# Latent attention and routed experts on one core: where the split q and k are stored, and which queue loads their stacks

## The chip, the cores and the metric

The kernel runs on one core of one Trainium2 chip. The metric is device time in microseconds (us) of one execution of the whole program: the median of the runs. Engines are named as the profile names them: PE is TensorE (PEld its weight loads), DVE VectorE, ACT ScalarE, POOL GpSimd, SP SyncE; SPq is SP's queue of transfer issues.

## The reference, cut to what matters

Input: `x` of 16 sequences of 512 tokens of 128 values.

```python
Q = (x @ Wq.T).reshape(b, t, h, d)                       # 16 heads of 8
latent_k, latent_v = x @ Wk_down.T, x @ Wv_down.T        # 64 latent values
q_lat  = einsum('bthd,hdl->bthl', Q, q_to_latent)
logits = einsum('bthl,bsl->bhts', q_lat, latent_k) / sqrt(64)   # causal
attn   = softmax(where(causal, logits, -1e30))
heads  = einsum('bhtl,hld->bthd', attn @ latent_v, v_up)
x = layernorm(x + heads.reshape(b, t, 128) @ Wout.T)
# experts: the best 2 of 8 by x @ w_gate, softmax over the two,
# y = (silu(x @ w1[e]) * (x @ w3[e])) @ w2[e]
x = layernorm(x + sum of the two y, weighted)
```

## The kernel before, in words

The program has two phases. The first takes the 16 sequences ("batches") one after the other through attention, layernorm and routing; it fills the first 830 us or so of the span. The second runs the experts over 136 jobs of 128 rows and adds up. The change touches the first phase only.

The kernel folds `q_to_latent` into k, so scores are an 8-wide product of q and k for each of 16 heads. To have float32 accuracy from bf16 matmuls, q and k are each split into three bf16 parts that add up to the float32 value: part 0 is the rounded value (ACT, L732), part 1 the rounded rest (DVE makes the rest at L867, ACT rounds it at L726), part 2 what is then left (POOL, `last_part`, L463). Six products of parts are wanted, so the stacks that the matmuls read hold six blocks of 8 rows, 48 rows for even and 48 for odd heads. `BLOCKS` says which part each of the six blocks ("places") is. The parts lie in SBUF with head and dimension along the partitions, the stacks need block and dimension along the partitions with heads beside each other, so the parts go out to a DRAM scratch (`parts_q`, `parts_k`, six planes of 128 KB each) and come back as `q_stack` and `k_stack`, two transfers of 384 KB each. Three buffers exist of each.

The work is a software pipeline written out by hand. `step(b)` of every engine is one turn; in turn b the scores and exponentials of batch b are made (40 units: `QUADS` of four heads, g = 0 to 3, with 10 units k = 0 to 9 in each), the row maxima of batch b+1 for quads 1 to 3, then, at g = 3, those of quad 0 of batch b+2. So the stacks of batch b+2 (called `far`) are first read by PE at (g, k) = (3, 0) of turn b, by L549 in `max_bank`, which waits on `stack_loaded` (L540). Projections of `far` are at (0, 2) and (0, 6), its parts are made from (0, 2) to (1, 2). `prev` is b-1, whose heads are normalized and projected in turn b; `done` is b-2, whose rows are scattered to the experts' regions by POOL (L472).

PE runs through its units in a fixed order: a maximum unit of one batch, a score unit of another (`score_unit`, which waits for the exp of two units before), a mask, and at k = 4, 5, 7, 9 a part of attention with the probabilities. ACT takes each score unit through exp (L710), with small jobs between. DVE takes the maxima (L848). POOL clears the future of the probabilities (L454).

SP issues nearly every transfer of this phase, in one fixed order per turn, and a wait in it holds back all that is behind it. Before the change the order of a turn is: next x (L343); six stores of q's parts once the last part of q is made (L318 to L321); two heads stores (L337); load of q's stack (L331); denominators and numerators of `prev` (L361, L363); six stores of k's parts; load of k's stack after these have landed (L326); reciprocals out (L370), wait for their landing, reciprocals back, broadcast (L373); two heads stores; six rows of maxima (L384). The broadcast reciprocals are what POOL multiplies by at L492 (`headsT`), which PE needs at (3, 7), L674.

## Time and profile before

| what | value |
|---|---|
| three runs | 1188.19, 1195.66, 2581.01 us; median 1195.66 |
| the profiled execution's own time | 1193.19 us |
| its span | 1191.4 us, on average 0.856 of the full TensorE clock granted |
| attention phase, steady turn | 46 to 49 us |
| busy over the span | PE 873.2, DVE 714.8, ACT 597.4, POOL 541.2 us |
| DMA | 125.33 MB, mean 105 GB/s |

Busy times are sums over both phases and PE's are modelled ends of pipelined matmuls, so they say little about a turn. A turn is read in the timeline, one engine after the other: a row's bracket gives how long the engine stood idle before it and what ended that. Since turns repeat nearly to the hundredth, one turn stands for most of them: the one from 362.2 to 410.2 us and the next one, 48.0 us later.

### The profile page before, as it was taken

To read this page: it belongs to the slowest core of one execution; us is meant where nothing else is said; L and a number is where in the kernel's file an instruction comes from. 1 tells how busy PE (TensorE), PEld (TensorE's weight loads), DVE (VectorE), ACT (ScalarE), POOL (GpSimd) and SP (SyncE) were. 2 spreads that over 40 slices of the span, in tenths; PEclk is the share of its full clock that TensorE was granted. 3 is DMA by queue.
4 is the path that set the end of the run, shared out by engine and by line. 5 is a ranking of instruction groups with operands and counts; after the bars stand their busy time and mean duration, and the time that the engine had idled before them with its cause. 6 is when DMAs were issued, how large, how long until landed. Compare 5 with 4: busy or idle time off the path is not lost. (4 is left out here: it accounts for less than half of the span.)

```text
span 1191.4 us, 23945 instructions
## 1 busy us (share of the span) xinstructions
PE 873.2 (73%) x7455; PEld 447.5 (38%) x7456; DVE 714.8 (60%) x1753; ACT 597.4 (50%) x1355; POOL 541.2 (45%) x706
## 2 busy tenths in 40 slices
PE   3466867888778679687786887988239999999800
PEld 1223333434334334343343343322216666666500
DVE  2565657668668667685685766822245555555455
ACT  1115646646556456474564564654015555555537
POOL 3103324454554545544544445355335555555651
PEclk9958889879889899898897898876559999999955
DMA  3435268264363462643634526121112222222295
GB/s 94 87 77 116 69 156 210 74 157 122 84 174 90 119 142 84 147 119 81 172 92 118 136 68 155 36 72 56 49 55 77 73 73 74 72 73 71 60 258 165
DMA packets 122395, 125.33 MB, mean 105 GB/s; under 512 B 23979, under 2 KB 102317, under 8 KB 119232
## 3 DMA queue, kind: packets, MB, share of 16 engines
q1 hardware_dynamic: 113856, 107.22, 36.1%
q0 software_dynamic: 8448, 16.93, 4.6%
q8 instruction: 54, 0.88, 0.3%
q14 instruction: 37, 0.30, 0.1%
HBM read 59.13 MB, written 64.69 MB: 104 GB/s over the span
## 5 line engine op out<-in xcount | busy, mean ns | idle before, releaser
L710 ACT ACTIVATE probs<-score 128x512 f32<-128x512 f32 x640 | 364.4, 599 | 330.3 <-PE score L524 327.7
L848 DVE TENSOR_REDUCE part_max<-maxs 128x8 f32<-128x1024 f32 x320 | 386.0, 1217 | 229.0 <-PE maxs L576 227.9
L454 POOL TENSOR_SCALAR_AFFINE_SELECT probs<-probs 128x512 f32<-128x512 f32 (+1 forms) x320 | 175.0, 547 | 400.7 <-ACT probs L710 397.8
L549 PE MATMUL maxs<-k_stack,q_stack 48*128 48x512 bf16 (+3 forms) x1024 | 233.5, 335 | 130.1 <-DMA k_stack<-parts_k 117.2
L524 PE MATMUL score<-q_stack,k_stack 51*128 51x512 bf16 (+3 forms) x1024 | 265.1, 332 | 17.8 <-ACT probs L710 10.1
L601 PE MATMUL attn<-probs,v_aug 128*32 128x512 f32 (+3 forms) x2048 | 219.0, 504 | 1.8 <-POOL probs L454 1.8
L1099 POOL DMA_INDIRECT expert_results<-res,res_to x136 | 133.7, 983 | 120.9 <-DVE res_to L1228 101.5
L549 PEld LDWEIGHTS maxs<-k_stack,q_stack 48*128 48x128 bf16 x1024 | 73.5, 99 | 295.7 <-DMA k_stack<-parts_k 121.6
L574 PE MATMUL maxs<-ahead,rows_of 64*128 64x256 bf16 (+1 forms) x640 | 164.1, 276 | 0.0
L472 POOL DMA_INDIRECT expert_rows<-image,row_i x128 | 127.9, 999 | 41.8 <-issue 28.2
L1135 PE MATMUL psH<-w,rowsT 128*128 x272 | 141.3, 601 | 4.9 <-ACT rowsT L1179 4.6
L576 PE MATMUL maxs<-ahead,rows_of 64*128 64x128 bf16 (+1 forms) x640 | 134.6, 221 | 0.0
L524 PEld LDWEIGHTS score<-q_stack,k_stack 51*128 51x128 bf16 x1024 | 73.5, 98 | 70.4 <-ACT probs L710 51.3
L1157 PE MATMUL psY<-w2s,hidT 128*128 x544 | 84.7, 278 | 6.9 <-issue 6.9
L1183 ACT ACTIVATE gate<-psH 128x256 f32<-128x256 f32 x136 | 52.2, 384 | 65.3 <-PE psH L1135 65.3
L1231 DVE TENSOR_TENSOR hid<-gate,psH 128x256 f32<-128x256 f32 x136 | 57.3, 421 | 35.2 <-ACT gate L1183 25.3
L1228 DVE CAST res_to<-rows 128x1 uint32<-128x1 f32 x136 | 20.9, 154 | 95.0 <-PE psH L1135 94.9
L1189 ACT ACTIVATE res<-psY,rows 128x128 f32<-128x128 f32 x136 | 50.0, 368 | 52.8 <-PE psY L1157 52.5
L576 PEld LDWEIGHTS maxs<-ahead,rows_of 64*128 64x128 bf16 x640 | 65.2, 107 | 28.4 <-issue 14.0
L1157 PEld LDWEIGHTS psY<-w2s,hidT 128*128 128x128 f32 x544 | 71.4, 191 | 10.7 <-issue 10.5
L1149 PEld LDWEIGHTS psT<-ident,hid 128*128 128x128 f32 x272 | 37.5, 140 | 73.7 <-DVE hid L1231 35.1
L574 PEld LDWEIGHTS maxs<-ahead,rows_of 64*128 64x128 bf16 x640 | 62.5, 102 | 5.9 <-issue 1.3
(153 smaller groups left out, 1021.0 us busy)
## 6 DMA issues: line engine op xcount, KB each, us to landing
heads<-heads_out SPq DMA_DIRECT2D x64, 256.0 KB, 2.6
parts_q<-q_parts SPq DMA_DIRECT2D x96, 128.0 KB, 2.4
parts_k<-k_parts SPq DMA_DIRECT2D x96, 128.0 KB
q_stack<-parts_q SPq DMA_DIRECT2D x32, 384.0 KB, 5.9
k_stack<-parts_k SPq DMA_DIRECT2D x32, 384.0 KB, 6.4
rows<-expert_rows SPq DMA_DIRECT2D x136, 65.0 KB
ya<-expert_results SPq DMA_DIRECT2D x32, 256.0 KB, 5.4
x<-_attn_hidden_states_dram SPq DMA_DIRECT2D x16, 256.0 KB, 3.0
```

The lines of the kernel that those rows point to most:

```text
L454: pool.affine_select(out=blocks, in_=blocks, compare_op=ALU.is_ge, fill=0.0, base=0, pattern=pattern, channel_multiplier=-1).then_inc(s_tr ...
L472: pool.indirect_dma_start(out=xs_dram, out_offset=bass.IndirectOffsetOnAxis(ap=row_i[:, i, j:j + 1], axis=0), in_=image[:, i, j, :], in_of ...
L524: return pe.matmul(bank[:, c0:c0 + T - P * j], ks[lo:lo + R, HP * g + pr, P * j:P * j + P], qs[lo:lo + R, HP * g + pr, P * j:T], start=sta ...
L549: pe.matmul(bank[:, c0:c0 + P * (i + 1)], qs[lo:lo + MAX_ROW, HP * g + pr, P * i:P * i + P], ks[lo:lo + MAX_ROW, HP * g + pr, 0:P * (i + 1 ...
L574: pe.matmul(cols, rows_of[lo:lo + HALF, 0], ahead[lo:lo + HALF, 0:n], start=False, stop=True, skip_group_check=True)
L576: last = pe.matmul(cols[:, :, HALF:P], rows_of[lo:lo + HALF, 1], ahead[lo:lo + HALF, 0:n, 0:HALF], start=False, stop=True, skip_group_chec ...
L601: last = pe.matmul(attn[CT * q:CT * (q + 1), P * j:T], v_aug[:, b.buf, v0:v0 + CT], src, start=j == 0, stop=j == TT - 1)
L710: act.activation(probs[:, g % 2, k, :], score[:, k % 2], ACT.Exp).then_inc(s_exp, 1)
L848: dve.tensor_reduce(part_max[:, kind, :, at:at + 4], maxs[:, (g * MB + m) % 2].rearrange("p c (i t) -> p c i t", t=P), AX.X, ALU.max)\
L1099: pool.indirect_dma_start(out=y_dram, out_offset=bass.IndirectOffsetOnAxis(ap=res_to[:, u:u + 1], axis=0), in_=res[:, u, :], in_offset=Non ...
L1135: pe.matmul(psH[:, v, :], rowsT[:, u % TR, :], w13[:, bass.ds(x, 1), :].rearrange("p o f -> p (o f)"), start=True, stop=True).then_inc(s_h, 1)
L1157: last = pe.matmul(psY[:, v, 0:E], hidT[:, v, c, :], w2s[:, bass.ds(x2, 1), c, :].rearrange("p o e -> p (o e)"), start=c == 0, stop=c == F ...
```

## The change

Every part goes out when it is made, by one transfer that writes all the planes which hold it (the source is read once per plane, by a stride of nothing), so there are three stores of 3, 2 and 1 planes for q and three for k where there were six and six. So that one stride reaches the planes of a part, `BLOCKS` puts the same six products in another order; and the order of the 128 rows in `q_parts` and `k_parts` is by dimension first, so that a plane is one run of rows. The stores stand in SP's order between the two heads stores. The loads of both stacks move from SP's queue to ACT's, behind the exps (1, 4) and (1, 7), each behind a wait for its three stores. POOL makes k's last part after (1, 0) instead of (1, 2).

```diff
-BLOCKS = ((0, 0, 0, 1, 1, 2), (0, 1, 2, 0, 1, 0))
+BLOCKS = ((2, 1, 0, 0, 0, 1), (0, 0, 0, 2, 1, 1))
...
-            def store_parts(b, w):
-
-                sp.wait_ge(s_parts, 2 * b.num + w + 1)
-                for place, p in enumerate(BLOCKS[w]):
-                    sp.dma_start(parts_dram[w][b.buf][place].rearrange("d h t -> h d t"), qk_parts[w][:, p, :])\
-                      .then_inc(s_pst[w][b.buf], 16)
-
-            def load_stack(b, w):
...
+            def store_part(b, w, p):
+
+                sp.wait_ge((s_hi, s_mid, s_parts)[p], 2 * b.num + w + 1)
+                places = [n for n, part in enumerate(BLOCKS[w]) if part == p]
+                pitch = places[1] - places[0] if len(places) > 1 else 1
+                dst = parts_dram[w][b.buf][places[0]:places[-1] + 1:pitch].rearrange("n d h t -> (d h) n t")
+                src = qk_parts[w][:, p:p + 1, :].to_broadcast([P, len(places), T])
+                sp.dma_start(dst, src).then_inc(s_pst[w][b.buf], 16)
...
-                if far.exists:
-                    store_parts(far, 0)
-                    if not prev.exists:
-                        store_parts(far, 1)
                 if prev.exists:
                     store_heads(prev, 2)
+                if far.exists:
+                    for w, p in ((0, 0), (0, 1), (1, 0), (0, 2), (1, 1)):
+                        store_part(far, w, p)
+                    store_part(far, 1, 2)
+                if prev.exists:
                     store_heads(prev, 3)
-                if far.exists:
-                    load_stack(far, 0)
-                if prev.exists:
...
-                if far.exists:
-                    if prev.exists:
-                        store_parts(far, 1)
-                    load_stack(far, 1)
...
-                        if (g, v) in ((0, 4), (1, 2)) and far.exists:
+                        if (g, v) in ((0, 4), (1, 0)) and far.exists:
                             last_part(g)
...
+            def load_stack(b, w):
+
+                parts, stack = parts_dram[w][b.buf], (q_stack, k_stack)[w][b.buf]
+                act.wait_ge(s_pst[w][b.buf], PARTS * 16 * (b.round + 1))
+                act.wait_ge(s_zero[b.buf], 1)
+                wait(act, s_sc, exps(b.plus(-STACK), QUADS - 1, EB - 1))
+                for e in range(2):
+                    src = parts.rearrange("n d h t -> (n d) h t")[:, G * e:G * (e + 1)]
+                    act.dma_start(stack[HALF * e:HALF * e + MAX_ROW], src).then_inc(s_stk[b.buf], 16)
...
+                        if (g, k) in ((1, 4), (1, 7)) and far.exists:
+                            load_stack(far, int(k == 7))
...
             def in_order(ap):
-                return ap.rearrange("p (e g d) -> p e g d", e=2, d=D)
+                return ap.rearrange("p (d e g) -> p e g d", e=2, d=D)
```

SP, one steady turn, from the next x to the rows of maxima. Before:

```order
L343 DMA x1<-n_L0_attn_hidden_states_dram 128x4x128
L320 DMA parts_q0<-q_parts 16x8x512 x6
L337 DMA heads_0<-heads_out 128x512 x2
L331 DMA q_stack0<-parts_q0 48x4096 x2
L361 DMA denom<-heads_0 128x1x64
L363 DMA numer<-heads_0 128x1x512
L320 DMA parts_k0<-k_parts 16x8x512 x6
L331 DMA k_stack0<-parts_k0 48x4096 x2
L370 DMA recip_0<-rden 128x64
L373 DMA rden_all<-recip_0 128x1x512
L337 DMA heads_1<-heads_out 128x512 x2
L384 DMA q_stack2<-max_parts 1x32x128 x6
```

The same turn in the changed kernel (its line numbers are its own):

```order
L329 DMA heads_0<-heads_out 128x512
L323 DMA parts_q0<-q_parts 128x3x512
L323 DMA parts_q0<-q_parts 128x2x512
L323 DMA parts_k0<-k_parts 128x3x512
L323 DMA parts_q0<-q_parts 128x512
L323 DMA parts_k0<-k_parts 128x2x512
L323 DMA parts_k0<-k_parts 128x512
L329 DMA heads_0<-heads_out 128x512
L351 DMA denom<-heads_0 128x1x64
L353 DMA numer<-heads_0 128x1x512
L356 DMA recip_0<-rden 128x64
L359 DMA rden_all<-recip_0 128x1x512
```

The stack loads are gone from SP, the reciprocals stand right behind the numerators, and one heads store is behind all six part stores.

ACT, the second quad (g = 1) of a turn, from v's copy (L721, L717 in the changed kernel) to the odds. Before:

```order
L721 ACTIVATE v_aug<-misc 128x64x8
L710 ACTIVATE probs<-score 128x512 x3
L745 ACTIVATE xT<-misc 128x512
L710 ACTIVATE probs<-score 128x512 x5
L748 ACTIVATE odds<-gap 128x4
```

Changed:

```order
L717 ACTIVATE v_aug<-misc 128x64x8
L706 ACTIVATE probs<-score 128x512 x3
L743 ACTIVATE xT<-misc 128x512
L706 ACTIVATE probs<-score 128x512
L695 DMA q_stack<-parts_q 48x4096 x2
L706 ACTIVATE probs<-score 128x512 x3
L695 DMA k_stack<-parts_k 48x4096 x2
L706 ACTIVATE probs<-score 128x512
L746 ACTIVATE odds<-gap 128x4
```

Four issues of transfers now stand between exps, two behind exp 4 and two behind exp 7, and with them two waits that ACT did not have.

## Rows read from the trace of the kernel before

**Rows 1.** All waits: engine, line, releaser, us in total, times, longest.
```profile
PE maxs L549 <- DMA k_stack<-parts_k: 117.2, 16, 16.4
```

**Rows 2.** PE's timeline: start, us, instruction, idle before and releaser.
```profile
38.79 0.62 PE L549 MATMUL maxs<-k_stack,q_stack 48*128 48x512 bf16 x2 [16.37 <-DMA k_stack<-parts_k]
71.67 0.62 PE L549 MATMUL maxs<-k_stack,q_stack 48*128 48x512 bf16 x2 [5.61 <-DMA k_stack<-parts_k]
...
398.73 0.61 PE L549 MATMUL maxs<-k_stack,q_stack 48*128 48x512 bf16 x1 [7.74 <-DMA k_stack<-parts_k]
...
406.03 1.16 PE L674 MATMUL misc<-woutT,headsT 128*128 128x128 f32 x8 [0.24 <-DVE max_rest L888]
```

**Rows 3.** SP's queue, timeline of the next turn: start, us of issuing, transfer, count.
```profile
422.53 3.79 SPq L320 DMA_DIRECT2D parts_q<-q_parts  x6
431.67 3.86 SPq L320 DMA_DIRECT2D parts_k<-k_parts  x6
439.07 0.77 SPq L331 DMA_DIRECT2D k_stack<-parts_k  x2
439.89 0.42 SPq L370 DMA_DIRECT2D recip<-rden  x1
```

**Rows 4.** ACT's timeline, first and second quad of that turn.
```profile
413.86 0.59 ACT L732 ACTIVATE q_parts<-misc 128x512 bf16<-128x512 f32 x1
...
425.07 0.60 ACT L710 ACTIVATE probs<-score 128x512 f32<-128x512 f32 x1
426.78 0.60 ACT L710 ACTIVATE probs<-score 128x512 f32<-128x512 f32 x1 [1.10 <-PE score L524]
427.98 1.08 ACT L710 ACTIVATE probs<-score 128x512 f32<-128x512 f32 x2 [0.60 <-PE score L524]
429.26 0.60 ACT L710 ACTIVATE probs<-score 128x512 f32<-128x512 f32 x1 [0.20 <-PE score L524]
```

**Rows 5.** POOL's timeline, parts of q and k, then around the stall before 446.01.
```profile
421.36 1.15 POOL L463 TENSOR_TENSOR q_parts<-q_rest,q_parts 128x512 bf16<-128x512 f32 x1
423.56 0.41 POOL L454 TENSOR_SCALAR_AFFINE_SELECT probs<-probs 128x256 f32<-128x256 f32 x1 [1.05 <-ACT probs L710]
427.82 1.17 POOL L463 TENSOR_TENSOR k_parts<-k_rest,k_parts 128x512 bf16<-128x512 f32 x1
...
440.87 0.98 POOL L472 DMA_INDIRECT expert_rows<-image,row_i  x1 [0.17 <-issue]
447.91 0.40 POOL L454 TENSOR_SCALAR_AFFINE_SELECT probs<-probs 128x256 f32<-128x256 f32 x1 [6.06 <-ACT probs L710]
451.37 1.29 POOL L492 TENSOR_TENSOR headsT<-numer,rden_all 128x512 f32<-128x512 f32 x1
```

**Rows 6.** DVE's timeline at the same place.
```profile
437.63 0.54 DVE L877 RECIPROCAL rden<-denom 128x64 f32<-128x64 f32 x1
```

**Rows 7.** Landing by line: stack loads, recip out, recip back; last, the page's issues.
```profile
DMA to landing us min/median/max: 4.5/6.3/10.2
DMA to landing us min/median/max: 1.4/6.2/6.6
DMA to landing us min/median/max: 3.0/3.3/3.6
...
parts_q<-q_parts SPq DMA_DIRECT2D x96, 128.0 KB, 2.4
```

**Rows 8.** From:to, length, busy (xcount) PE, PEld, DVE, ACT, POOL; clock, DMA share, GB/s.
```profile
350.50:398.70 48.20, 36.97 (x389) 17.62 (x389) 33.83 (x72) 27.12 (x53) 23.43 (x33) 0.89 0.49 118
638.40:686.80 48.40, 40.66 (x389) 19.00 (x389) 34.33 (x72) 27.22 (x53) 23.41 (x33) 0.85 0.48 118
...
374.50:391.60 17.10, 14.99 (x186) 7.48 (x186) 15.13 (x39) 11.94 (x24) 8.62 (x15) 1.00 0.78 192
391.60:398.70 7.10, 0.00 (x0) 0.00 (x0) 1.29 (x5) 0.00 (x0) 2.07 (x3) 0.67 0.74 135
398.70:404.00 5.30, 5.27 (x35) 2.15 (x36) 2.95 (x3) 3.01 (x6) 2.95 (x4) 0.50 0.51 164
```

More of the change, by code:

```diff
@@ L314, in _ @@
             sp.dma_start(vup[:, H // 2:H], v_up[H // 2:H].rearrange("h l d -> l h d")).then_inc(s_w, 16)
-            def store_parts(b, w):
-                sp.wait_ge(s_parts, 2 * b.num + w + 1)
-                for place, p in enumerate(BLOCKS[w]):
-                    sp.dma_start(parts_dram[w][b.buf][place].rearrange("d h t -> h d t"), qk_parts[w][:, p, :])\
-                      .then_inc(s_pst[w][b.buf], 16)
-            def load_stack(b, w):
-                parts, stack = parts_dram[w][b.buf], (q_stack, k_stack)[w][b.buf]
-                sp.wait_ge(s_pst[w][b.buf], len(BLOCKS[w]) * 16 * (b.round + 1))
-                sp.wait_ge(s_zero[b.buf], 1)
-                wait(sp, s_sc, exps(b.plus(-STACK), QUADS - 1, EB - 1))
-                for e in range(2):
-                    src = parts.rearrange("n d h t -> (n d) h t")[:, G * e:G * (e + 1)]
-                    sp.dma_start(stack[HALF * e:HALF * e + MAX_ROW], src).then_inc(s_stk[b.buf], 16)
+            def store_part(b, w, p):
[5 more added lines that the diff above has]
+                sp.dma_start(dst, src).then_inc(s_pst[w][b.buf], 16)
             def store_heads(b, g):
```

2 lines of the change are left out of this document (1 added, 1 removed).

## The prediction

> **What bounds the kernel now.** I read the list of waits first. Its one large wait of PE itself in the first phase is L549 on the transfer of k's stack: 117.2 us in 16 waits [rows 1]. One wait per turn, so the timeline of PE comes next: the first two are 16.37 and 5.61 us, the other 14 hold 117.2 - 22.0 = 95.2 us, 6.8 each, of which 7.74 before 398.73 is typical [rows 2]. There PE, and behind it ACT and DVE, stand still from 391.0 (398.73 less 7.74), at the start of quad 3. What PE waits for is read in SP's queue, in the turn that follows 48.0 us later: the six stores of q begin at 422.53, k's at 431.67, k's load at 439.07 [rows 3], and that lands 6.3 us later in the median [rows 7]. PE would have needed it at 439.0. Now see what SP waited for: part 2 of q, made by POOL at 422.51, begins the chain, but part 0 of q was ready at 414.45 [rows 4, 5]. So the chain is late by SP's order: twelve issues of 0.6 us, parts that lay ready, and k behind q. The rest of the turn, 48.2 - 7.7 = 40.5 us, is PE's own work and its short waits: its clock is 1.00 in the stretch ahead of the stall, and PE is busy 15.0 of 17.1 us there [rows 8].
>
> **Stores, part by part.** The same twelve planes of 128 KB are written. Six issues replace twelve; at 3.79 us for six that is 0.63 each [rows 3], 3.8 us less of SP's time, which I assume unchanged by the number of planes. Against what they wait for: q part 0 goes out at 414.5 instead of 422.5, q's last part at 422.5 instead of 425.7 to 426.3. POOL's select at (1, 0) ends at 423.97, so k's last part is made from there to 425.1 instead of 428.99 (1.17 us of work) [rows 5], and SP issues its store at 425.2. SP has nothing to do before: it stood until 422.53. No price, the cover being that idle time.
>
> **When the stores have landed.** The trace has no store of three planes. One plane lands 2.4 us after issue [rows 7]; a stack load of three times its size takes 4.5 at least. Only the single-plane stores of part 2 come last: 422.5 + 2.4 = 424.9 for q, 425.2 + 2.4 = 427.6 for k; with the 4.5 of the larger transfer 427.0 and 429.7. I take 2.4, as that is the row of the same size and form.
>
> **ACT's two loads.** The exp of unit 4 ends at 425.67, and ACT then stands 1.10 us until the next score at 426.78 [rows 4]. Two issues cost 0.77 us on SP [rows 3] and I take the same on ACT: done at 426.5, ahead of 426.78, at no price. Its cover is those 1.1 us; if the store lands at 427.0, exp 5 is late by 1.0, and as PE lets a score wait for the exp two units before, most of that reaches PE: 14 times 1.0 = 14 us. That is my upper end; the lower is nothing. Behind exp 7 (ends 429.06) the next exp starts at 429.26: the issues push it 0.6 us back, to 429.9. PE's next dependent score is the first of quad 2, about 1.5 us later, and the exp after that starts at 431 anyway; no price. Queued behind ACT's waits are exps, odds and heads copies, all before the end of the turn.
>
> **When k's stack is there.** Issued at 429.1 to 429.9, with 6.3 us to land: 436.2, where PE comes to it at 439.0. The 10.2 us of the worst row would give 440.1. Is there transfer time enough? DMA share times length gives 0.78 x 17.1 + 0.74 x 7.1 = 18.6 us of work between the first store and the stall's end [rows 8]. Eight of the twelve planes now go before 422.5 or so, 1.05 MB at 192 / 0.78 = 246 GB/s, 4.3 us. The other 14.3 us have 16.5 us until 439.0. So it fits, by 2 us, and this is the tightest place. I take the stall as gone: 95.2 us.
>
> **What is late next.** Without the stall, whatever used it to catch up shows. POOL ends its third scatter 2.9 us after PE's end of quad 2 (440.87 + 0.98 against 439.0); from the next select to the end of `headsT` is 447.91 to 452.66, 4.8 us [rows 5]. So `headsT` is ready 7.6 us into quad 3. PE now takes L674 7.3 us after its restart [rows 2], part of it at half the clock. So PE waits at L674, and quad 3 is 0.3 us longer counted from its start. I charge 14 x 0.3 = 4 us. This also eats the gain of the clock: the stall leaves PE at 0.50, which is 1.2 GHz, for 5.3 us after restart [rows 8]; at full clock its units, busy 5.27 of them, would take between 2.65 and 5.3 us, and I take the middle, 4.0. If POOL were not in the way, 14 x (0.3 + 1.3) = 22 us more would be won: the lower end. The reciprocals: made at 438.17 [rows 6], their store now free of k's load ahead of it. The rows give 1.4 to 6.6 us of landing with 6.2 in the median, all of the long ones behind a stack load. With up to 2.5 us, plus 3.3 us for the way back [rows 7], they are at POOL by 444.0, which needs them at 445.3. No price, 1.3 us to spare.
>
> **Start of the program.** Turns -2 and -1 have nothing else to do. k's load is issued there only when all twelve stores have been issued and landed. Stores that go when made, and q's load right behind v's copy, bring both loads forward by about six issues, 3.8 us in each of the two turns [rows 3]. I take 8 us; the bounds are 0 (the engines set the pace there) and 12 (one more issue time per turn, and q's load while k is still being made).
>
> **Sum.** 1193.2 (the profiled execution, 1191.4 of span and 1.8 around it) - 95.2 + 4 - 8 = 1094. The median of the runs is 2.5 us above the profiled execution, so I forecast **1096 us**, with 1072 to 1115 as this case's own range.
>
> **Rivals.**
> B, **the load is still late**. For it: 14.3 us of transfers in 16.5, and k's load no longer has the engines alone but shares them with q's load, heads and denominators. The price: if the change saved no more than the issues, 3.86 us less one of 0.63, some 3.3 of 6.8 us would go and 3.5 stay; 14 x 3.5 = 49, 1145. Against it: two thirds of the stores are away before the crowd. The Trainium skill, "DMA: Bandwidth & Descriptors", section "Issuing engines are not separate DMA queues", has the rule that speaks for this rival: transfers begun by several engines run on the same 16 DMA engines, and starting them from several saves only the issuing time. The 0.74 to 0.78 of share fit that the engines are one pool; yet what the row shows late is when SP comes to the load, not the room, so I keep the larger gain. Chance 0.14.
> C, **the reciprocals stay slow**, at 6.2 us though no stack load is ahead: then POOL has them at 447.7 rather than 445.3, and PE stands 2.4 us more at L674 in 13 turns: 31 us, 1127. 0.08.
> D, **the clock**. The turn to 686.8 ran at 0.85 and PE's units took 44.3 us (48.4 - 4.06), against 40.5 at 0.89. The stall hid this, as it ended by SP's chain; now it would show in full. Two us on each of 14 turns: 28, 1124. If no turn had it, 7 less. 0.10.
> E, **slower**: ACT stands at (1, 4) for q's last store, with all exps queued behind it. PE halts two scores later, and the wait takes the place of the one removed. For a result above 1219, 2% over before, it has to cost 8.8 us per turn ((1219 - 1096) / 14), so it decides if the store with its repeated source lands 12 us or more after issue instead of 2.4; at 13 us ACT stands from 426.0 to 435.5, and 14 x 9.5 = 133 gives 1229. No transfer of parts, heads or recip in these rows takes that. 0.03.
> F, **nothing happens**: one store behind a wait that SP meets late (heads of quad 2 stand ahead of all of them) brings the chain back to where it was: 1190. ACT copies those heads (L738) ahead of part 0 of q (L732) in its own order, so I see no such wait. 0.05.
> The forecast has 0.60.
>
> **Range and chances.** 1070 to 1140: it holds the forecast's own range, C and D, and part of B; left out are the rest of B, E, F and the tails of the first, just under 0.2. A measurement tells about 2 us in a hundred, 24 us, from no change: faster by over 2% means below 1172. A to D lie there, 0.92; within 2% is F, 0.05; slower is E, 0.03.
>
> **What would show it.** PE's wait for k's stack is down to the two at the start; a steady turn is 40.6 us; ACT's transfer issues take 0.3 to 0.5 us each, and exp 5 still waits for PE's score, not for a transfer; POOL's `headsT` releases L674; recip lands in under 2.5 us. It is wrong if exp 5 starts late behind ACT's load, if L549 still names a stack, now perhaps q's, or if turns stay at 40.5 but the clock row drops below 0.9 between stalls.

## The result

The changed kernel took **1142.47 us** in the median of four runs (1138.43 to 1144.15), the kernel before 1191.93 on the same chip. The ratio is 0.9576, with a 95% interval from 0.9526 to 0.9627. So the change wins 49 us where about 100 were forecast, and the time lies above the forecast's range. One run of the kernel before took 2581.01 us; without it the median is 1188.19 and the gain 46 us. Of the runs of the kernel before that stand beside experiments 1 to 4, three of 1202 to 1205 us belong to a slower state and are left out.

The profiled execution of after took 1138.43 us, of which 1136.5 are its span. The clock row and two DMA queues of its page:

```profile
PEclk9958989988989989899889889885589999999955
q10 hardware_dynamic: 4096, 25.17, 11.6%
q1 hardware_dynamic: 108224, 82.04, 25.3%
```

q10 is ACT's queue, new in this kernel: 25.17 MB of stacks in 4096 packets, about 6 KB each. SP's q1 carries 82.04 MB in 108224 packets, under 1 KB each. The clock row shows eights and nines in every turn, so part of each turn runs below full speed. The first question is whether the wait of [rows 1] is gone. The list of waits of after (engine, line, releaser, us in total, times, longest):

```profile
PE score L510 <- ACT probs L706: 32.9, 53, 4.6
ACT probs L706 <- DMA parts_k<-k_parts: 27.5, 8, 4.4
PE misc L660 <- POOL headsT L478: 25.1, 10, 13.7
ACT probs L706 <- issue: 16.7, 4, 5.1
PE maxs L535 <- DMA k_stack<-parts_k: 15.4, 2, 13.3
```

It is: the 117.2 us in 16 waits are now 15.4 in two, both in the turns without work of their own at the start. A wait that was not there before stands in the second row: ACT, at an exp, is released by the **store** of k's parts, 27.5 us in 8 waits. The four waits of the fourth row stand at the same place, each at the exp behind the issues of k's load, so the two rows are one wait: 44.2 us in 12. Above it, PE waits 32.9 us for exps.

Where the rest of the gain went is read by turns. A turn begins with the first transpose of x. The twelve turns from the fourth begin to the sixteenth hold the same work in both kernels. First their window in the kernel before, then in after (from:to, length, busy us and instructions of PE, PEld, DVE, ACT, POOL; granted clock, DMA share, GB/s):

```profile
124.42:696.95 572.53, 450.25 (x4644) 212.82 (x4641) 402.84 (x827) 324.95 (x633) 271.01 (x385) 0.88 0.49 124
```

```profile
116.45:650.20 533.75, 457.37 (x4645) 210.22 (x4641) 410.02 (x826) 322.19 (x633) 270.00 (x385) 0.91 0.51 133
295.92:340.89 44.97, 38.89 (x390) 18.01 (x390) 34.66 (x73) 26.96 (x54) 23.32 (x34) 0.89 0.49 126
475.07:516.00 40.93, 35.17 (x390) 16.85 (x390) 34.37 (x73) 26.81 (x54) 23.34 (x34) 1.00 0.54 139
319.30:328.30 9.00, 8.98 (x59) 3.38 (x63) 5.79 (x16) 5.13 (x11) 4.15 (x7) 0.50 0.64 113
498.45:507.45 9.00, 7.42 (x95) 3.36 (x90) 8.66 (x22) 6.29 (x13) 6.60 (x10) 1.00 0.56 93
```

The twelve turns take 533.75 us, 44.5 each. At the 40.6 us of the prediction they would take 487, so these turns alone hold 46.6 us, about the whole miss of 46 (1142 against 1096). Two of the twelve are close to the forecast, 41.0 us (163.54 to 204.58) and 40.93 us (475.07 to 516.00); the other ten take 44.2 to 47.1. The second and third rows put such a turn beside the good one. It is 4.04 us longer for the same 390 matmuls, and PE is *busy* 3.72 us more; it stands idle only 0.3 us more. The last two rows are the same stretch of the two turns, 23.38 us after their start: at a granted clock of 0.50, which is 1.2 GHz, PE gets 59 matmuls done in 9 us while hardly ever idle; at 1.00 it does 95. So the missing time is mostly matmuls at half clock, not waits.

What comes right before that stretch is in ACT's, SP's and PE's timelines (start, us, instruction, count, idle before and releaser):

```profile
311.36 0.33 SPq L323 DMA_DIRECT2D parts_k<-k_parts  x1
...
310.78 0.31 ACTq L695 DMA_DIRECT2D q_stack<-parts_q  x1
...
317.83 0.78 ACTq L695 DMA_DIRECT2D k_stack<-parts_k  x2
318.67 0.60 ACT L706 ACTIVATE probs<-score 128x512 f32<-128x512 f32 x1 [3.37 <-DMA parts_k<-k_parts]
...
319.32 0.60 PE L510 MATMUL score<-q_stack,k_stack 51*128 51x512 bf16 x1 [1.25 <-ACT probs L706]
```

ACT starts q's load at 310.78 (the second half at 311.12), and SP issues k's last store at 311.36. That store has landed only at 317.8, 6.5 us later. ACT is behind exp (1, 7) by then, in front of k's load, and waits for it; it has stood 3.37 us when the next exp, (1, 8), starts; PE's first score of quad 2 needs that exp and is 1.25 us late. Then the clock falls. The issues between 300 and 400 us (transfer, queue, count, KB each, median us to landing) show that only the *last* store is slow:

```profile
parts_k<-k_parts SPq DMA_DIRECT2D x3, 384.0 KB, 2.5
parts_k<-k_parts SPq DMA_DIRECT2D x3, 256.0 KB, 2.2
parts_k<-k_parts SPq DMA_DIRECT2D x2, 128.0 KB, 6.5
k_stack<-parts_k ACTq DMA_DIRECT2D x4, 384.0 KB, 5.6
```

Three planes land in 2.5 us and two in 2.2, but the single one, which runs beside q's load, in 6.5. Microsecond by microsecond, PE around its wait in the bad turn (two rows), and at the same place of the good turn:

```profile
318.00:319.00 1.00, 0.06 (x1) 0.00 (x0) 0.65 (x1) 0.33 (x1) 0.00 (x0) 0.77 0.44 90
319.00:320.00 1.00, 0.68 (x5) 0.24 (x7) 0.00 (x0) 0.84 (x3) 0.09 (x1) 0.50 0.82 254
...
495.00:496.00 1.00, 0.50 (x17) 0.48 (x18) 0.97 (x3) 0.00 (x0) 0.16 (x1) 1.00 0.80 191
496.00:497.00 1.00, 1.00 (x18) 0.55 (x15) 0.99 (x2) 0.55 (x2) 0.00 (x0) 1.00 0.75 195
```

PE is busy 0.06 of the microsecond in which the clock falls; in the good turn it is never below half in these. All ten of the longer turns fall to half clock at this place, 22 to 25 us after their start, for 7 to 11 us; the two good ones do not. In the ten, ACT stands 2.9 to 5.1 us in front of exp (1, 8), and PE 0.7 to 4.6 us for it. In the two good turns there is no such wait: in the one from 475.07 the store lands in 5.1 us and ACT's next exp is released by PE's score; in the one from 163.54 q's load is issued only at 180.07, behind k's last store, which lands in 2.1. So wait and low clock go together in all twelve. They do not meet in the same microsecond everywhere: in the turn from 385.69, PE's wait is over at 409.3 and the clock falls between 410 and 411, with PE busy.

**The theory** that the experiments test: q's load, issued from a second queue, delays k's last store; ACT, which waits for that store, holds back an exp and PE; and PE then runs at half clock. **Rivals:** the low clock comes by itself in a turn without stall, whatever ACT waits for; the merged stores, with their repeated source, are slow; and ACT's issues themselves are the cost. Of the half-clock stretches, the experiments count those that begin 22 to 28 us after the start of a turn, where the change has them.

### The profile page after: what moved, and what is told of

It reads as the page before. It is cut to its first block and busy times, and to the rows that moved or that the text cites. A ratio compares the mean times of both kernels' runs of the same rounds, so it can differ in the third digit from the quotient of the medians.

```text
span 1136.5 us, 23849 instructions
## 1 busy us (share of the span) xinstructions
PE 876.0 (77%) x7455; PEld 444.6 (39%) x7456; DVE 722.8 (64%) x1753; ACT 594.1 (52%) x1355; POOL 540.0 (48%) x706
## 3 DMA queue, kind: packets, MB, share of 16 engines
q1 hardware_dynamic: 108224, 82.04, 25.3%
q10 hardware_dynamic: 4096, 25.17, 11.6%
## 5 line engine op out<-in xcount | busy, mean ns | idle before, releaser
L510 PE MATMUL score<-q_stack,k_stack 51*128 51x512 bf16 (+3 forms) x1024 | 260.0, 324 | 40.9 <-ACT probs L706 32.9
L535 PE MATMUL maxs<-k_stack,q_stack 48*128 48x512 bf16 (+3 forms) x1024 | 230.6, 328 | 28.5 <-DMA k_stack<-parts_k 15.4
L560 PE MATMUL maxs<-ahead,rows_of 64*128 64x256 bf16 (+1 forms) x640 | 161.5, 273 | 0.0
L535 PEld LDWEIGHTS maxs<-k_stack,q_stack 48*128 48x128 bf16 x1024 | 75.8, 98 | 197.6 <-issue 119.1
L562 PEld LDWEIGHTS maxs<-ahead,rows_of 64*128 64x128 bf16 x640 | 64.0, 105 | 22.9 <-issue 8.0
L1147 PEld LDWEIGHTS psT<-ident,hid 128*128 128x128 f32 x272 | 37.5, 140 | 73.7 <-DVE hid L1229 35.8
L560 PEld LDWEIGHTS maxs<-ahead,rows_of 64*128 64x128 bf16 x640 | 61.0, 100 | 6.1 <-issue 1.4
```

What stands on the lines that cost most here:

```text
L510: return pe.matmul(bank[:, c0:c0 + T - P * j], ks[lo:lo + R, HP * g + pr, P * j:P * j + P], qs[lo:lo + R, HP * g + pr, P * j:T], start=sta ...
L535: pe.matmul(bank[:, c0:c0 + P * (i + 1)], qs[lo:lo + MAX_ROW, HP * g + pr, P * i:P * i + P], ks[lo:lo + MAX_ROW, HP * g + pr, 0:P * (i + 1 ...
L560: pe.matmul(cols, rows_of[lo:lo + HALF, 0], ahead[lo:lo + HALF, 0:n], start=False, stop=True, skip_group_check=True)
L562: last = pe.matmul(cols[:, :, HALF:P], rows_of[lo:lo + HALF, 1], ahead[lo:lo + HALF, 0:n, 0:HALF], start=False, stop=True, skip_group_chec ...
```

## The experiments

Each kernel is an edit of the changed one, except where it says otherwise. Ratios are to the kernel before, run on the same chip in the same series (its medians there 1190.01, 1198.13 and 1198.84 us). A bare "..." in a diff stands for lines left out. The last table puts all of them side by side.

**1. k's load later on ACT.** The wait for k's stores is met three exps on, when they have landed.

```diff
-                        if (g, k) in ((1, 4), (1, 7)) and far.exists:
-                            load_stack(far, int(k == 7))
+                        if (g, k) in ((1, 4), (2, 0)) and far.exists:
+                            load_stack(far, int(k == 0))
```

> The changed kernel with k's stack load moved on ACT from behind exp (1, 7) to behind exp (2, 0); nothing else. In the changed kernel ACT stands there 3.4 us in most turns, turns take 44 to 45 us, and two turns (to 204.6 and to 516.0 us) take 41. Theory A (that wait of ACT, with the low clock that follows it, is what was missing of the gain): k's stores land 6.5 us after issue at about the time exp (2, 0) ends, ACT no longer waits over 0.5 us, turns are 41 us, 12 turns times 3.7 us = 44 us less: about 1098 us. Theory B (the turn is bound by something else, such as POOL's chain to headsT or DVE, and ACT's wait only takes its place in time): turns stay within 1 us of 44.5, time 1130 to 1142.

Measured 1126.62 us (1120.67 to 1129.0), ratio 0.9454 [0.9389, 0.9518]: between the two times. The waits:

```profile
ACT probs L706 <- DMA parts_k<-k_parts: 5.2, 2, 2.7
```

ACT's wait for the store is down from 44.2 us in 12 waits to 5.2 in 2, while the store lands as late as before (6.4 us). But the turns are still 41.1 to 45.6 us, and the half clock is still there. In five of the twelve turns it begins at the old place, in four of these without any wait of ACT for the store; in six it begins 34 us after the start. One of the six, in the windows around it:

```profile
412.00:413.00 1.00, 0.32 (x4) 0.20 (x6) 0.86 (x6) 0.67 (x2) 0.38 (x2) 1.00 0.23 73
413.00:414.00 1.00, 0.69 (x12) 0.44 (x11) 1.00 (x2) 0.65 (x2) 0.83 (x2) 0.97 0.95 266
414.00:415.00 1.00, 1.00 (x8) 0.47 (x12) 1.00 (x2) 0.93 (x3) 0.64 (x2) 0.50 0.78 298
```

This is quad 3, where PE has waits for DVE (1.83 us for a part of the maxima, then 0.88 us for the row maxima). In all six turns the first of them is 1.1 to 2.1 us long, and why DVE is late stands in the same list of waits:

```profile
DVE rden L875 <- DMA denom<-heads: 8.5, 8, 1.6
```

The change has no such wait. SP's heads store stands right behind k's last store, and SP starts the denominators only when it has landed: 7.5 us after issuing it (351.23 to 358.76) in the turn from 335.41, and 5.3 us (298.01 to 303.26) in a turn of experiment 3, where q's load has another form. So the edit removed ACT's wait but not the crowd of transfers, and the heads and denominators in that crowd now hold DVE back; that it is q's load which delays them is read off these two turns and was not tested apart. By the medians 16 of the 46 us go back with ACT's wait, and taking it away does not keep the clock up.

**2. Both loads behind k's stores.** Nothing runs beside the last store.

```diff
-                        if (g, k) in ((1, 4), (1, 7)) and far.exists:
-                            load_stack(far, int(k == 7))
+                        if (g, k) == (1, 7) and far.exists:
+                            load_stack(far, 0)
+                            load_stack(far, 1)
```

> The changed kernel with q's stack load moved on ACT from behind exp (1, 4) to behind exp (1, 7), directly ahead of k's; nothing else. Theory A1 (k's last stores land late because q's stack load, issued 0.5 us before them from the other queue, takes the engines): without it k's last store lands 2.4 to 3 us after issue, ACT does not wait, both loads start near the end of exp 7 and are in 8 to 9 us later, about where PE asks; turns of 41 to 42 us, 1095 to 1115 us. Theory A2 (the stores are slow by themselves, by the repeated source or by three of them in a row): k's store still lands 5 us or more after issue, ACT waits as before, and q's stack is later too: 1145 to 1170 us.

Measured 1123.82 us (1121.72 to 1129.32), ratio 0.9458 [0.9394, 0.9522]. Issues between 300 and 400 us:

```profile
parts_k<-k_parts SPq DMA_DIRECT2D x3, 128.0 KB, 1.7
k_stack<-parts_k ACTq DMA_DIRECT2D x6, 384.0 KB, 10.6
```

and from the waits of the whole span:

```profile
PE maxs L535 <- DMA k_stack<-parts_k: 43.7, 14, 13.3
```

The store lands in 1.7 us: what delays it is q's load, shown. No exp waits for the store, though four issues in a row now hold ACT's exps for 11.9 us in 9 waits. And k's load, now behind q's, takes 10.6 us and PE waits for it again, which is rival B's picture (43.7 us in 14 waits, 15.4 of them in the two at the start, by the change's own row, and some 28 in the other twelve). The landing is as the theory said, the time is above the best case: taking the load away only moves its bytes to where they delay k's.

**3. q's load in small packets.** The load stays where it is; the groups are taken alternately, so that each row is 1 KB instead of 8 KB contiguous, and the load is four transfers of 192 KB instead of two of 384.

```diff
-                    src = parts.rearrange("n d h t -> (n d) h t")[:, G * e:G * (e + 1)]
-                    act.dma_start(stack[HALF * e:HALF * e + MAX_ROW], src).then_inc(s_stk[b.buf], 16)
+                    src = parts.rearrange("n d h t -> (n d) h t")
+                    if w == 0:
+                        for odd in range(2):
+                            act.dma_start(stack[HALF * e:HALF * e + MAX_ROW, odd:G:2],
+                                          src[:, G * e + odd:G * (e + 1):2]).then_inc(s_stk[b.buf], 16)
+                    else:
+                        act.dma_start(stack[HALF * e:HALF * e + MAX_ROW], src[:, G * e:G * (e + 1)]).then_inc(s_stk[b.buf], 16)
...
```

> The changed kernel with q's stack load in rows of 1 KB (every second head in one transfer, so that neighbouring rows of 1 KB cannot become one of 8 KB; four issues instead of two), at the same place. If the engines take turns between the two queues packet by packet, k's stores with 1 KB packets wait now behind 1 KB instead of 8 KB packets and land 3 to 4 us after issue instead of 6.5; ACT's wait goes from 3.4 to under 1 us and the time to 1100 to 1115 us, unless ACT's two more issues (0.8 us) show. If only the bytes in flight count (or the stores are slow by themselves), k's stores land as late as before, and small packets can only make the load longer: 1142 to 1165 us.

Measured **1104.4 us** (1096.34 to 1111.34), ratio 0.9303 [0.9237, 0.9369], 38 us under the change by the medians, 33 by the ratios (0.0273 of 1194), from one edit of a load's shape. The profiled execution is the fastest of its four, at 1096.34. Issues between 300 and 400 us:

```profile
parts_k<-k_parts SPq DMA_DIRECT2D x2, 128.0 KB, 4.6
```

ACT's timeline in one turn, where the wait for the store is 1.29 us instead of 3.37:

```profile
302.03 0.79 ACTq L700 DMA_DIRECT2D k_stack<-parts_k  x2
302.87 0.60 ACT L711 ACTIVATE probs<-score 128x512 f32<-128x512 f32 x1 [1.29 <-DMA parts_k<-k_parts]
```

And the windows of the twelve turns, and of two single turns:

```profile
112.72:610.71 497.99, 428.68 (x4644) 204.69 (x4641) 405.75 (x827) 322.99 (x633) 270.12 (x385) 0.97 0.54 142
...
282.19:322.84 40.65, 34.63 (x390) 16.92 (x390) 34.41 (x73) 26.92 (x54) 23.32 (x34) 1.00 0.54 140
322.84:365.11 42.27, 37.45 (x390) 17.68 (x390) 33.82 (x73) 27.03 (x54) 23.38 (x34) 0.92 0.51 138
```

Set the first row against after's: 35.8 us less, of which 28.7 us are PE busy time for the same matmuls (457.37 against 428.68) at a clock of 0.97 instead of 0.91, and 7.1 us idle. The good turn is 40.65 us long, the predicted 40.6. Seven of its twelve turns have no half clock at all, and only the first has it at the old place. So the same bytes, cut smaller, let the store through sooner, the wait falls to a third, and most of the low clock goes too. Which part of the cut does it is not separated: the rows are 1 KB instead of 8, and when the store is issued (297.64) only two of the four transfers, 384 KB, are ahead of it, where the change had all 768 KB ahead.

**4. Both loads back on SP.** The merged stores go out when made, as in the change, but SP loads q's stack behind k's last store and k's behind the heads of quad 3. ACT issues nothing.

```diff
...
                     store_part(far, 1, 2)
+                    load_stack(far, 0)
                 if prev.exists:
                     store_heads(prev, 3)
+                if far.exists:
+                    load_stack(far, 1)
...
```

> The changed kernel with both stack loads back on SP's queue: q's directly behind k's last store, k's behind the heads store, ACT free of transfers and waits. The stores as changed. This is the part of the change that stores each part when made, without the change of queue. On one queue k's last store is ahead of q's load, so by theory A1 it lands 2.4 to 3 us after issue, and k's stack is there by 324 in a turn where PE asks at 325. Theory A1: no wait of ACT, turns of 41 us, 1095 to 1110 us, if denominators and reciprocals behind the loads on the same queue do not become late (then 1 to 3 us per turn more, up to 1140). Theory A2 (stores slow by themselves): k's load starts at 318, PE waits 1 to 3 us for it, 1115 to 1145 us.

Measured 1115.88 us (1105.74 to 1116.95), ratio 0.9352 [0.9273, 0.9431]: 27 us *better* than with the loads on ACT. The store lands in 1.7 us, and no exp waits for one. ACT is not quite free of transfers, though: its copy of the heads waits for a heads store, which stands behind q's load on SP's queue.

```profile
ACT heads_out L738 <- DMA heads<-heads_out: 9.1, 13, 2.7
```

That wait is 0.43 us in the turn of this row:

```profile
240.38:284.64 44.26, 39.15 (x389) 17.66 (x390) 34.53 (x73) 27.12 (x54) 23.41 (x34) 0.88 0.49 129
```

The clock is 0.88 here, though no wait of PE in the turn is over 1 us. In eight of the twelve turns it falls at the place where it fell in the change. That speaks for the first rival: ACT's wait for the store is not needed for the clock to fall there.

**5. Small packets, and k's load one exp later.** Experiment 3 with the second place moved.

```diff
...
-                        if (g, k) in ((1, 4), (1, 7)) and far.exists:
-                            load_stack(far, int(k == 7))
+                        if (g, k) in ((1, 4), (1, 8)) and far.exists:
+                            load_stack(far, int(k == 8))
```

> q's stack load in 1 KB rows as in the run before (which gave 1104 us, turns of 40.7, and left ACT 1.1 us of wait for k's store at (1, 7)), and k's stack load one exp later, behind (1, 8). If ACT's waits are all that was left to gain there: no wait of ACT for a store, turns still 40.7 because POOL's headsT bounds quad 3, fewer stretches of low clock: 1095 to 1104 us. If the clock's low stretches have nothing to do with ACT's wait, they stay as many as in the run before and the time is 1100 to 1110.

Measured 1100.49 us (1096.57 to 1102.55), ratio 0.918 [0.9155, 0.9204]. By the ratio that is better than experiment 3 (0.9303, intervals apart); the times themselves, measured on two chips, overlap. The waits:

```profile
ACT probs L711 <- issue: 0.8, 2, 0.5
PE misc L660 <- POOL headsT L478: 22.5, 9, 13.7
```

ACT's wait for stores is gone altogether: the first row is all that its exps wait for beside PE's scores. The low clock is not gone, seven of the twelve turns have a stretch of it. What PE waits for next is the second row, POOL's `headsT`.

**6. Both loads in small packets.** The same for k's stack, eight issues in all.

```diff
-                    src = parts.rearrange("n d h t -> (n d) h t")[:, G * e:G * (e + 1)]
-                    act.dma_start(stack[HALF * e:HALF * e + MAX_ROW], src).then_inc(s_stk[b.buf], 16)
+                    src = parts.rearrange("n d h t -> (n d) h t")
+                    for odd in range(2):
+                        act.dma_start(stack[HALF * e:HALF * e + MAX_ROW, odd:G:2],
+                                      src[:, G * e + odd:G * (e + 1):2]).then_inc(s_stk[b.buf], 16)
...
```

> Both stacks loaded in 1 KB rows, four issues each, at the changed kernel's places. The trade between queues packet by packet says: k's last store still lands 4.4 us after issue (against 6.5 in the changed kernel); k's load no longer holds back the denominators, reciprocals and scatters that run beside it, so these land sooner; k's load itself lands as late as before or up to 2 us later, and has 2 us to spare. About 1100 us as with q alone; over 1115 if 1 KB rows cost the load its pace or ACT's 0.8 us of further issues show.

Measured 1124.57 us (1119.11 to 1133.14), ratio 0.9397 [0.9342, 0.9452], where about 1100 was expected: worse than with q alone, by 20 us in the medians and 11 in the ratios. ACT's timeline:

```profile
314.90 3.46 ACTq L696 DMA_DIRECT2D k_stack<-parts_k  x4
318.40 0.60 ACT L708 ACTIVATE probs<-score 128x512 f32<-128x512 f32 x1 [3.54 <-issue]
```

The four issues take 3.46 us instead of 0.8 for two, and hold up the exp by as much as the store did in the change; q's four in the same turn took 1.9. All 64 issues of k's load have a median of 0.465 us and a longest of 1.827. So the last rival holds in such a turn: ACT's issuing can be the cost. Only three of the twelve turns have a wait of over 3 us there, though. In six more the clock falls at the same place without one, and what makes it fall in these is open.

**7. One plane per store.** Twelve single-plane stores, each when its part is made; loads on ACT.

```diff
...
-                dst = parts_dram[w][b.buf][places[0]:places[-1] + 1:pitch].rearrange("n d h t -> (d h) n t")
-                src = qk_parts[w][:, p:p + 1, :].to_broadcast([P, len(places), T])
-                sp.dma_start(dst, src).then_inc(s_pst[w][b.buf], 16)
+                for n in places:
+                    sp.dma_start(parts_dram[w][b.buf][n].rearrange("d h t -> (d h) t"), qk_parts[w][:, p, :])\
+                      .then_inc(s_pst[w][b.buf], 16)
...
```

> The changed kernel with each plane stored by its own transfer again (12 stores of 128 KB in place of 6 of one to three planes), each part still as soon as it is made, loads on ACT as changed. It undoes 'by one transfer' alone. SP has 0.6 us per issue and stands idle between parts. Theory A1 (k's last store is late because of q's load): the same picture, ACT waits 3.4 us, 1138 to 1150 us. Theory that the merged transfers themselves make stores late: ACT's wait shrinks and the time falls under 1125. If merging was worth the issue time, k's last store goes out 0.6 us later behind two stores of part 1: up to 1155.

Measured 1148.75 us (1142.14 to 1153.84), ratio 0.9576 [0.9527, 0.9625], the ratio of the change itself. ACT's wait is the same too, 45.8 us in 12 against 44.2. Merging the planes neither gains nor costs anything that can be measured; the rival on merged stores falls.

**8. The kernel before with only its loads on ACT.** An edit of the kernel before: the stores stay where and when they were.

```diff
...
-                if far.exists:
-                    load_stack(far, 0)
...
-                    load_stack(far, 1)
...
+                        if (g, k) in ((1, 4), (1, 7)) and far.exists:
+                            load_stack(far, int(k == 7))
...
```

> The kernel before with one part of the change alone: both stack loads issued by ACT behind exps (1, 4) and (1, 7); the twelve stores stay where they were, all behind the last part, k's behind numerators. ACT must then wait at (1, 4) until 428.7 (q's last store issued at 426.3, 2.4 us to land) where its exp ended at 425.7, and at (1, 7) until k's stores, issued up to some 435 us, have landed at 438, where its exp ended at 429. So ACT waits 3 and 8 us in a turn; PE's wait for the stack is nearly gone and waits for exps stand in its place: turns of 47 to 51 us with more low clock, 1185 to 1240 us. This is the mechanism of the prediction's rival E (ACT's wait takes the place of the one removed) made large. If ACT's waits cost little because exps catch up: 1150.

Measured 1263.46 us (1262.09 to 1271.25), ratio 1.0551 [1.0533, 1.0568]: slower, and by more than expected. The waits:

```profile
ACT probs L707 <- DMA parts_k<-k_parts: 115.1, 13, 9.7
ACT probs L707 <- DMA parts_q<-q_parts: 51.8, 13, 5.4
PE score L511 <- ACT probs L707: 128.6, 68, 7.6
```

This is rival E's mechanism at full size: the load's wait on a compute engine stops all its exps, and PE two scores on. The change has ACT wait for the same stores at the same places; what it has besides is that the stores go out when their parts are made, and k's last part is made earlier.

**9. k's last part made later.** POOL makes it behind (1, 2) again, so that its store is issued some 4 us later and meets less of q's load.

```diff
-                        if (g, v) in ((0, 4), (1, 0)) and far.exists:
+                        if (g, v) in ((0, 4), (1, 2)) and far.exists:
```

> The changed kernel with one part of the change undone: POOL makes k's last part after (1, 2) again, not after (1, 0). The part is then there some 4 us later, at 315 instead of 311.3 in a turn of the changed kernel, where q's stack load (issued at 310.8, 5.6 us to land) has a good 1 us left. Theory A1 (q's load holds k's last store back packet by packet): the late store lands 2.5 to 3.5 us after issue instead of 6.5, thus at about 318 as before, ACT waits the same 3 to 4 us, and the time is within 1% of 1142: the move of POOL's work gains nothing as long as q's load is ahead. If each store needed its 6.5 us whatever runs beside it, ACT would wait 7 us and the time would be 1185 or more.

Measured 1160.96 us (1157.37 to 1164.9), ratio 0.9675 [0.9626, 0.9724]: 1.6% above the change where at most 1% was expected. Issues between 300 and 400 us, and the waits:

```profile
parts_k<-k_parts SPq DMA_DIRECT2D x2, 128.0 KB, 3.8
```

```profile
ACT probs L706 <- DMA parts_k<-k_parts: 49.7, 11, 5.9
```

The store's own time shrinks from 6.5 to 3.8 us as the theory has it, so four microseconds later in the making are only about one in the landing (ACT's wait is 4.41 us in the turn from 304.42, 3.37 in the change). What was mispriced is that one more microsecond: 18 us over the kernel. The twelve turns take 20.3 us more than in the change, half of it idle (10.1) and half busy at a lower clock (10.2), and now all twelve fall to half clock behind ACT's wait.

**10. `headsT` ahead of POOL's scatter.** Experiment 5, and POOL does the multiplication of heads and reciprocals at (3, 1) before the scatter of that select, not after it.

```diff
...
+                    if (g, v) == ((3, 1) if b.exists else (3, 2)) and prev.exists:
+                        wait_apart(pool, s_rl[prev.buf], 16 * (prev.round + 1), s_passed_pool)
+                        wait_apart(pool, s_num[prev.buf], 16 * (prev.round + 1), s_passed_pool)
+                        wait_apart(pool, s_op, prev.num, s_passed_pool)
+                        pool.tensor_tensor(headsT[:], numer[:], rden_all[:], ALU.mult).then_inc(s_ht, 1)
                     place = TRI * g + v - (TRI * QUADS - TT * TOP)
...
```

> q's stack in 1 KB rows and k's load behind exp (1, 8) (1100 us, turns of 40.6 to 42.7), and POOL multiplies headsT ahead of the scatter of its select (3, 1) instead of behind it. The prediction had POOL's chain to headsT as the bound of quad 3 (PE waits 1.0 us at its projection of the heads in those turns). If so, headsT is ready 1.0 to 1.2 us sooner, PE's wait for it goes, and 13 turns are 0.7 to 1.0 us shorter: 1088 to 1094 us. If the maxima on DVE or the reciprocals bind right behind it, or the clock's low stretches hide it, within 3 us of 1100.

Measured **1096.69 us** (1094.93 to 1102.91), ratio 0.9148 [0.9113, 0.9183], the fastest kernel of this study. It is 8.5% under the kernel before and 4% under the change, though against experiment 5 only 4 us, short of what was expected and with intervals that overlap. The waits:

```profile
PE misc L659 <- POOL headsT L446: 13.5, 2, 12.5
```

The steady waits for `headsT` are gone (22.5 us in 9 in experiment 5). But in the windows its twelve turns come to 504.19 us, at a clock of 0.95, against 501.09 in experiment 5: that the move of `headsT` is itself a gain is not shown. Its shortest turns at full clock, 39.9 to 40.1 us against 40.65 in experiment 5, hint at one.

**All together.** The same twelve turns in each profiled execution, by the windows view; the landing is the median of the issues between 300 and 400 us:

| kernel | twelve turns, us | PE busy | PE idle | clock | k's last store lands, us | median of the runs |
|---|---|---|---|---|---|---|
| before | 572.53 | 450.25 | 122.28 | 0.88 | | 1191.93 |
| after | 533.75 | 457.37 | 76.38 | 0.91 | 6.5 | 1142.47 |
| 1 k's load later | 526.88 | 449.12 | 77.76 | 0.92 | 6.4 | 1126.62 |
| 2 both behind k's stores | 517.39 | 444.42 | 72.97 | 0.93 | 1.7 | 1123.82 |
| 3 q in small packets | 497.99 | 428.68 | 69.31 | 0.97 | 4.6 | 1104.4 |
| 4 loads on SP | 521.37 | 450.41 | 70.96 | 0.92 | 1.7 | 1115.88 |
| 5 q small, k later | 501.09 | 436.35 | 64.74 | 0.95 | 5.0 | 1100.49 |
| 6 both small | 525.33 | 457.52 | 67.81 | 0.92 | 4.0 | 1124.57 |
| 7 one plane per store | 542.20 | 464.81 | 77.39 | 0.90 | | 1148.75 |
| 8 before, loads on ACT | 634.94 | 486.18 | 148.76 | 0.81 | | 1263.46 |
| 9 k's last part late | 554.06 | 467.56 | 86.50 | 0.89 | 3.8 | 1160.96 |
| 10 headsT first | 504.19 | 439.59 | 64.60 | 0.95 | 4.7 | 1096.69 |

Twelve of the good turn at 475.07 would be busy 422.0 and idle 69.1 us. After is above that by 35.3 us of busy time and 7.3 us idle. Among the edits of the change, the idle time moves by 22 us from one to the other, the busy time by 39, for the same count of matmuls within one. Each row is a single execution: those of after and of 3 are the fastest of their runs, those of 1, 4, 5, 8, 9 and 10 the slowest, so rows a few microseconds apart, 3 and 5 above all, have no order.

## Why the prediction was wrong, step by step

**The step that failed is "When the stores have landed".** It sized k's last store at 2.4 us, by the row of the same size and form [rows 7], and put its landing at 427.6, 2.4 us after issue. It measured 6.5. The row was that of q's stores, which went out with no stack load under way. K's stores had one beside them already in the kernel before, q's, issued in the turn of [rows 3] (SP's timeline) at

```profile
429.13 0.79 SPq L331 DMA_DIRECT2D q_stack<-parts_q  x2
```

and there SP had issued the last of k's six by 435.53 (431.67 + 3.86) and could start k's load, which waits for their landing, only at 439.07, 3.5 us later. The prediction itself put q's load in front of k's last store, from another queue, and did not ask what it does to it; the 4.5 us that it kept as upper bound came from size, not from company. Experiment 2 shows it: without q's load beside it the same store lands in 1.7 us. The form of the load counts as well: cut into four transfers of 1 KB rows it leaves the store at 4.0 to 5.0 us (experiments 3, 5, 6 and 10).

**"ACT's two loads", behind exp 7, fell with it.** The issue itself costs what was said (0.78 us for two, 0.6 forecast as delay), but it comes after a wait, and exp (1, 8) starts 3.37 us after ACT was ready for it; such a wait stands in ten of the twelve turns. The upper bound of 14 us was given for q's load only, at (1, 4). There the step held: exp 5 waits 1.10 us for PE's score and not for the load:

```profile
313.01 0.60 ACT L706 ACTIVATE probs<-score 128x512 f32<-128x512 f32 x1 [1.10 <-PE score L510]
```

**The clock, rival D, had 0.10 and came in full, but mostly behind the wait.** Priced at two us per turn, it measured 35.3 / 12 = 2.9 us. The forecast took the full-clock turn as the normal one. In the change ten turns fall to half clock around PE's wait for the late exp, and the two without that wait do not; with a shorter wait (3) 28.7 us of busy time are gone. But without it (1, 4) the busy time is still 449 and 450 us, and the clock falls at the same place in four and in eight turns that have no wait for the store. So ACT's wait goes with the low clock and is not its only occasion. By the medians 16 us of the 46 go back when the wait is taken out, 38 when q's load is cut small. In 1 part of the difference is seen: DVE waits for the denominators, PE 1.1 to 2.1 us for DVE, and the clock falls there; the turns of 3 that keep it have only the 0.88 us for the row maxima. **What brings the clock down in the turns without such a wait is open.**

**The rule weighed under rival B** is borne out for the part that speaks of sharing: the Trainium skill, "DMA: Bandwidth & Descriptors", section "Issuing engines are not separate DMA queues", has it that transfers begun by several engines interleave on the same 16 DMA engines. The trace agrees: 6.5 us beside q's load, 1.7 without. The prediction applied it to k's *load*, where there was room (5.6 us to landing between 300 and 400 us, 6.3 charged), and not to k's *store*, where it bit. Its other half, that a second issuer saves issuing time alone, sets no great hope on ACT's queue, and the runs go further: against SP's queue it made the kernel 27 us slower with the new stores (after against experiment 4), and 65 us slower with the old (experiment 8).

**What held.** The stall on k's stack: 95.2 us were to go, and of the 16 waits only the two at the start are left. The start of the program: k's stacks release PE here (PE's timeline)

```profile
35.50 0.61 PE L535 MATMUL maxs<-k_stack,q_stack 48*128 48x512 bf16 x2 [13.32 <-DMA k_stack<-parts_k]
64.82 0.62 PE L535 MATMUL maxs<-k_stack,q_stack 48*128 48x512 bf16 x2 [2.05 <-DMA k_stack<-parts_k]
```

against 38.79 and 71.67 in [rows 2]: 3.3 and 6.9 us earlier, where 8 in all were charged. The reciprocals come fast, so rival C is out. SP's queue has their store and then the way back, which starts when they have landed:

```profile
327.09 0.33 SPq L356 DMA_DIRECT2D recip<-rden  x1
328.55 0.51 SPq L359 DMA_DIRECT2D rden_all<-recip  x1
```

That is 1.5 us, under the 2.5 allowed. **What is late next** is also as said. PE's timeline at the output projection:

```profile
337.26 1.13 PE L660 MATMUL misc<-woutT,headsT 128*128 128x128 f32 x8 [0.90 <-POOL headsT L478]
```

POOL's `headsT` releases PE. And where neither ACT's wait nor the low clock comes, the turn is 40.9 to 41.0 us in after and 40.6 to 41.6 in experiment 3; the sum of the parts was right for a turn that the kernel had only twice in twelve. That the gain of the clock would be eaten by POOL is visible too. The kernel before was busy 37.5 us in a turn and idle 3.4 beside its stall (450.25 / 12; 122.28 / 12 less 6.8). The good turn is busy 35.17 and idle 5.8, and ends in the same 40 to 41 us.

**Rivals.** B did not come in the change (k's load lands in time), only in experiment 2. E's mechanism came at the other wait, (1, 7) and k's store instead of (1, 4) and q's, at 3.4 us instead of the 8.8 from which it would decide; in experiment 8 it did decide. F is out. What the list lacked was E in small, together with D: two cases that had been priced as alternatives came in the same turns.

## What to carry to other kernels

Before pricing a small transfer by its row in the old trace, ask what the change puts beside it: a load in 8 KB rows from a second queue made a 128 KB store take 6.5 us instead of 1.7, and the same load in 1 KB rows and twice as many transfers 4.0 to 5.0. A wait for a transfer that is written into a compute engine's stream stops everything queued behind it, so put the load behind instructions late enough that it has landed, or leave it to a queue that does nothing else. Price a small wait of TensorE not by its length but by what a turn costs with and without it: 1.25 us of waiting stood ahead of 9 us and more at half clock. When a wait has been edited away, look where its cause comes through next: in experiment 1 the same crowd of transfers held DVE instead of ACT.

## What the runs showed of the hardware

- **A load on another queue delays a small store, and its form decides by how much.** 128 KB landed in 1.7 us without the load, in 4.0 to 5.0 beside one in 1 KB rows, in 6.5 beside one in 8 KB rows. That the queues take turns packet by packet would fit, but nothing here shows single packets, and the load in 1 KB rows also had fewer bytes ahead of the store (384 KB against 768).
- **Issuing can slow down.** Two issues on ACT take 0.78 us; four in a row with many small rows took 1.9 us for q and 3.46 for k in one turn, and single ones up to 1.83 us. Whether the rows of one issue count, or what is still under way, was not separated.
- **Half clock can follow waits of a microsecond.** In the change the granted clock falls from 1.00 to 0.50 in each of the ten turns in which PE waits 0.7 to 4.6 us for the late exp, and PE is then almost never idle (0.02 us of the 9 shown), so the list of waits hides the cost; the granted clock of a window, and the busy time for the same count of matmuls, show it. In experiment 4 it fell without any wait of PE over 1 us, and what decides is open.
